# Key parts copied from SBUF to SBUF instead of through memory, in an eight-core attention and expert block

## The chip, the cores and the metric

The kernel runs on all 8 cores of one Trainium2 chip. Each core computes 256 of the 2048 rows of the output by itself; the cores exchange nothing. The metric is the device time of the slowest core in microseconds. A core has TensorE (PE), VectorE (DVE), ScalarE (ACT), GpSimd (POOL) and SyncE (SP); SP issues every DMA of this kernel, and 16 DMA engines carry the bytes.

## The reference

```python
# x: (1, 2048, 256), 16 heads of 16
q, k, v = (layernorm(x) @ W.T + b for W, b in ((Wq, bq), (Wk, bk), (Wv, bv)))   # q, k scaled by 16 ** -0.25
attn = softmax(where(causal, q @ k.T, -inf))
x = x + (attn @ v) @ Wo.T + bo
logits = layernorm(x) @ Wr                      # 8 experts, top 2, softmax over the two
x = x + sum(gate[e] * (layernorm(x) @ We[e] + be[e]) for e in range(8))
```

This is condensed from the reference. What matters here are the keys: every core needs the keys of all 2048 rows.

## The kernel before, in words

**Work and operands.** The 2048 rows are four chunks of 512 (`c`), and the 16 heads two halves of eight (`f`). A core projects all keys and values and its own 256 query rows. Scores are made in bf16 matmuls of float32 accuracy: each key and each query is split into three bf16 parts (high, middle, low), and the six products that matter are summed inside one matmul by stacking six blocks of 16 rows along the contracted axis (`RUNS`, `TERMS = 6`). The gathered key operand is `Ko`: partitions 0 to 47 hold the high part three times, 48 to 79 the middle part twice, 80 to 95 the low part once, and rows from 96 on a constant. `Qo` is the query operand laid out the same way with its own order.

**How a key item is made.** For one item `("K", c, f)` PE projects (line 482), ACT writes the high part (`split_high`, 683), DVE the rest (830), ACT the middle part (691) and POOL the low part (967), all into one of four slots (`K_SLOTS`) of `parts_k`, where partition 8d+j holds dimension d of head j. `Ko` wants dimension d on partition d of a block, with the heads side by side. This change of layout goes through memory: `store` (418) writes the 384 KB of an item to the scratch tensor `k_parts`, and when that has landed, `gather_keys` (406) reads it back in three DMAs of 48, 32 and 16 partitions with rows of 8 KB, 768 KB in all. Queries go the same way (`q_parts`, line 397), with the replicas made by a source that repeats.

**Order.** The list `ORDER` is written out by hand and every engine walks it, taking the items that are its own and waiting on semaphores. SP walks it too: it stores at each `mid` item, and gathers at certain ones. For chunk 0 and the queries these are, in order: two key stores, two query stores, the wait for the query stores, three `Qo` DMAs, then the six `Ko` DMAs of chunk 0, then the two stores of chunk 1, then their gathers and six small loads (`bo_sb` the first). Chunks 2 and 3 are gathered when both halves are there. After the last gather SP issues the expert weights `We` (442), which go into the buffer of `xT`.

**Who waits.** PE's `result` (line 509) makes the score maxima `M`. The first of them waits for the queries and for the keys of chunk 0, half 0 (`k_ops[0][0]`); half 1, chunk 1 and so on are waited for where they are first used. ACT's `split_high` waits before it reuses a slot: the keys of chunks 2 and 3 wait until the slots of chunks 0 and 1 have been read. The score matmuls (605), exponentials (729, 732), the products with the values (626) and the experts (561) follow.

Of the kernel before, what the change touches and what calls it, by code (L numbers as in the profile page):

```python
# [23 lines left out]
BF16 = mybir.dt.bfloat16  # L24
# [9 lines left out]
DH = D // H  # L34
# [7 lines left out]
FC = D // P  # L42
NT = S // P
CW = 512
NC = S // CW
# [5 lines left out]
HF = H // FC  # L51
# [6 lines left out]
PARTS = 3  # L58


RUNS = [(0, 3, 0), (1, 2, 3), (2, 1, 5)]
TERMS = sum(copies for _, copies, _ in RUNS)
# [7 lines left out]
K_SLOTS = 4  # L70
# [133 lines left out]
SPLITS = [i for i in ORDER if i[0] in ("Q", "K")]  # L204
# [3 lines left out]
K_ITEMS = [i for i in SPLITS if i[0] == "K"]  # L208
# [8 lines left out]
def build_program(nc, X, Xq, WqT, WkT, WvT, WoT, bq, bk, bv, bo, Wr, We, be, ident, sumsel, trimask, edgemask, out):  # L217
    ctx = ExitStack()
    with ctx:
        def sb(name, shape, dt=F32):  # L220
            return ctx.enter_context(nc.sbuf_tensor(name, shape, dt))

        def sem(name):
            return ctx.enter_context(nc.semaphore(name))


        q_d = nc.dram_tensor("q_parts", [PARTS, DH, HF, FC, NQ], BF16, kind="Internal").ap()
        k_d = nc.dram_tensor("k_parts", [NC, FC, PARTS, DH, HF * CW], BF16, kind="Internal").ap()

        x_sb = sb("x_sb", [P, NT, D])  # L230
        xq = sb("xq", [P, QB, D])
# [22 lines left out]
        Ko = sb("Ko", [P, NC, H, CW], BF16)  # L254
# [58 lines left out]
        pro_ready, experts_ready, copied = sem("pro_ready"), sem("experts_ready"), sem("copied")  # L313
        high_ready, rest_ready, mid_ready, low_ready = (
            sem(n) for n in ("high_ready", "rest_ready", "mid_ready", "low_ready"))
        stored = [sem(f"stored{v}") for v in range(len(SPLITS))]
        q_ops = sem("q_ops")
        k_ops = [[sem(f"k_ops{c}{f}") for f in range(FC)] for c in range(NC)]
        stream_ready, read_dve, read_act = sem("stream_ready"), sem("read_dve"), sem("read_act")
# [28 lines left out]
        def parts_of(item):  # L348

            if item[0] == "Q":  # L350
                return parts_q[:, item[1], :, :], NQ, bqk[:, 0, item[1]:item[1] + 1]
            return parts_k[:, K_ITEMS.index(item) % K_SLOTS, :, :], CW, bqk[:, 1, item[2]:item[2] + 1]

        def split_item(mid):

            return ("Q", mid[1]) if len(mid) == 2 else ("K", mid[1], mid[2])
# [3 lines left out]
        @block.sync  # L360
        def _(sp):
            xv = X.rearrange("(c t p) d -> c p t d", t=TC, p=P)

            def by_partition(w):
                return w.rearrange("(a p) n -> p a n", p=P)

            def load_x(c):
                sp.dma_start(x_sb[:, TC * c:TC * (c + 1), :], xv[c]).then_inc(x_loaded[c], 16)


            for half, loaded in enumerate((x0_half_loaded, x_loaded[0])):
                t = half * TC // 2
                sp.dma_start(x_sb[:, t:t + TC // 2, :], xv[0][:, t:t + TC // 2, :]).then_inc(loaded, 16)
            sp.dma_start(id_f[:, :], ident).then_inc(id_loaded, 16)
            sp.dma_start(xq[:, :, :], by_partition(Xq)).then_inc(xq_loaded, 16)
            sp.dma_start(wk[:, :, :], by_partition(WkT)).then_inc(wk_loaded, 16)
            for side, b in enumerate((bq, bk)):
                sp.dma_start(bqk[:, side, :], b.rearrange("(a p) -> p a", p=P),
                             allow_slow_non_contiguous=True).then_inc(wk_loaded, 16)
            sp.dma_start(wq[:, :, :], by_partition(WqT)).then_inc(wq_loaded, 16)  # L380
            load_x(1)
            sp.dma_start(wv[:, :, :], by_partition(WvT)).then_inc(wv_loaded, 16)
            for c in range(2, NC):
                load_x(c)
            sp.dma_start(tri[:, :], trimask).then_inc(masks_loaded, 16)
            sp.dma_start(edge[:, :, :], edgemask).then_inc(masks_loaded, 16)
            sp.wait_ge(ones_ready, 1)
            sp.dma_start(Ko[SR:P, :, :, :].rearrange("p c h w -> p (c h) w"),
                         ones[:, :].unsqueeze(1).broadcast_to([P - SR, NC * H, CW])).then_inc(ones_placed, 16)

            def gather_queries():

                for f in range(FC):
                    sp.wait_ge(stored[SPLITS.index(("Q", f))], 16)
                sp.wait_ge(q_frame, 1)
                for part, copies, blk in RUNS:
                    sp.dma_start(Qo[DH * blk:DH * (blk + copies), :, :, :].rearrange("p j f q -> p (j f q)"),
                                 q_d[part].rearrange("d j f q -> d (j f q)").unsqueeze(0)
                                 .broadcast_to([copies, DH, H * NQ])).then_inc(q_ops, 16)

            def gather_keys(item):

                sp.wait_ge(stored[SPLITS.index(item)], 16)
                _, c, f = item
                for _, copies, blk in RUNS:
                    sp.dma_start(Ko[DH * blk:DH * (blk + copies), c, HF * f:HF * (f + 1), :],
                                 k_d[c, f, 0:copies]).then_inc(k_ops[c][f], 16)

            def store(item):

                v = SPLITS.index(item)
                sp.wait_ge(low_ready, v + 1)
                src, w, _ = parts_of(item)
                if item[0] == "Q":
                    dst = q_d[:, :, :, item[1], :].rearrange("a d j q -> (d j) a q")
                else:
                    dst = k_d[item[1], item[2]].rearrange("a d (j q) -> (d j) a q", q=w)
                sp.dma_start(dst, src).then_inc(stored[v], 16)

            for item in ORDER:  # L420
                if item[0] == "mid":
                    store(split_item(item))
                    if item == ("mid", FC - 1):
                        gather_queries()
                        for f in range(FC):
                            gather_keys(("K", 0, f))
                    if len(item) == 3 and item[1] > 0 and item[-1] == FC - 1:
                        for f in range(FC):
                            gather_keys(("K", item[1], f))
                    if item == ("mid", 1, FC - 1):  # L430

                        sp.dma_start(bo_sb[:, :], bo.partition_broadcast(P)).then_inc(bo_loaded, 16)
                        sp.dma_start(sel[:, :, :], sumsel).then_inc(late_loaded, 16)
                        sp.dma_start(wo[:, :, :], WoT.rearrange("(g p) n -> p g n", p=P)).then_inc(late_loaded, 16)
                        sp.dma_start(wr_sb[:, :, :], by_partition(Wr)).then_inc(late_loaded, 16)
                        sp.dma_start(be_sb[:, :], be).then_inc(late_loaded, 16)
                        sp.dma_start(bv_sb[:, :], bv, allow_slow_non_contiguous=True).then_inc(late_loaded, 16)

            sp.wait_ge(copied, len(COPIED))
            sp.wait_ge(rest_ready, len(SPLITS))  # L440
            for e in range(E):
                sp.dma_start(we_sb[:, :, F * e:F * (e + 1)], We[e].rearrange("(a p) f -> p a f", p=P)).then_inc(we_loaded, 16)
            for qb in range(QB):
                sp.wait_ge(*emptied(LAST_SUMS[qb]))
                sp.dma_start(out[P * qb:P * (qb + 1), :], y[:, qb, :]).then_inc(y_stored, 16)
            sp.wait_ge(y_stored, 16 * QB)

        @block.tensor
        def _(pe):
# [45 lines left out]
            def result(item, bank):  # L495
                if item[0] == "M":
                    _, g, b, c = item
                    f = HG * g // HF
# [3 lines left out]
                        pe.wait_ge(ones_placed, 16)  # L502
                    if c == NC - 1 or g % (HF // HG) == 0 and b == 2 * c:

                        pe.wait_ge(k_ops[c][f], 16 * len(RUNS))

                    w = min(CW, KB * (b + 1) - CW * c)
                    for j in range(HG):
# [4 lines left out]
                elif item[0] == "turn":  # L513
                    _, qb, g = item
# [7 lines left out]
                elif item[0] == "D":  # L522

                    _, qb, g = item
# [4 lines left out]
                elif item[0] == "B":  # L529

                    _, qb, g = item
# [18 lines left out]
                elif item[0] == "E":  # L550
                    _, qb, e = item
# [96 lines left out]
        def _(act):  # L648
# [25 lines left out]
            def split_high(item):  # L674

                act.wait_ge(*filled(item))
                if item == SPLITS[0]:
                    act.wait_ge(wk_loaded, 48)
                if item in K_ITEMS and K_ITEMS.index(item) >= K_SLOTS:

                    act.wait_ge(stored[SPLITS.index(K_ITEMS[K_ITEMS.index(item) - K_SLOTS])], 16)
                parts, w, bias = parts_of(item)
                nc.scalar.activation(parts[:, 0, :], bank_of(item)[:, 0:w], ACT.Identity, bias=bias, scale=1.0)\  # L683
                    .then_inc(high_ready, 1)
# [385 lines left out]
```

## Time and profile before

| | |
|---|---|
| times of three runs | 175.99, 178.06, 179.10 us (median 178.06) |
| span of the profiled execution, slowest core (core 1) | 177.8 us |
| spans of the other cores | 170.2 to 173.7 us |
| busy share PE / DVE / ACT / POOL | 76% / 57% / 40% / 35% |
| chain that ended last | PE 50%, DMA 29%, DVE 6%, issue 5% |
| traffic | 19.31 MB in 15001 packets; memory read 13.13 MB, written 3.80 MB |

Only the span is listed for the profiled execution, no time of its own; the span lies within the times of the three runs, 0.3 us below their median. The trace counts from the first instruction. The span has a front part up to about 57 us, in which PE is idle for over 20 us, and a part behind it in which PE is busy nearly all the time. "Releaser" is what ended an idle time.

### The profile page before, as it was taken

The numbers are of one execution on the slowest core, as the hardware profiler recorded it, in microseconds if no ns is written. First come the engines' busy times: TensorE is split into PE (matmuls) and PEld (weight loads), VectorE is DVE, ScalarE is ACT, GpSimd is POOL, SyncE is SP. The second block draws the span as 40 slices with busy tenths as digits, with TensorE's granted clock in tenths as the row PEclk, the third lists the DMA queues.
The fourth block names the chain that finished last, engine by engine and source line by source line (L and its number), as shares of the span: only waits on it lengthen the run. The fifth ranks groups of instructions, "written<-read, shape, count | busy, mean of one in ns | idle before, by whom it ended". The sixth has DMA issues, their size and how long they took to land.

```text
span 177.8 us, 4452 instructions; the slowest of 8 cores (170.2 to 177.8 us)
## 1 busy us (share of the span) xinstructions
PE 135.3 (76%) x1780; PEld 88.7 (50%) x1780; DVE 100.5 (57%) x291; ACT 70.3 (40%) x142; POOL 61.5 (35%) x133
## 2 busy tenths in 40 slices
PE   3839999900000999799695559999999999998993
PEld 1235657600000353365353437676676587776771
DVE  5396469680000395856494616777978831135893
ACT  2032765410000043267453424673855777710100
POOL 2212086590000005466853806236155063441000
PEclk9965999996555599999999957999999999999999
DMA  4799999159971199989699960000000000000000
GB/s 137 211 263 255 191 194 266 28 116 164 126 206 63 52 194 166 241 160 186 192 186 178 266 209 0 4 4 0 4 4 4 0 4 4 7 0 4 18 11 30
DMA packets 15001, 19.31 MB, mean 109 GB/s; under 512 B 2077, under 2 KB 13989, under 8 KB 14117
## 3 DMA queue, kind: packets, MB, share of 16 engines
q1 hardware_dynamic: 14981, 19.03, 48.4%
q8 instruction: 14, 0.23, 0.5%
q14 instruction: 6, 0.05, 0.1%
HBM read 13.13 MB, written 3.80 MB: 95 GB/s over the span
## 4 chain that ended last, share of the span: by engine, by line
PE 50%; DMA 29%; DVE 6%; issue 5%; ACT 4%; SPq 3%; POOL 3%; DVEq 0%; ACTq 0%
DMA Ko<-k_parts 15%; PE OB L626 10%; PE ST L605 8%; PE ST L482 7%; PE ST L561 6%; PE MB L509 6%; DMA k_parts<-parts_k 5%; DMA q_parts<-parts_q 4%; DMA xq<-in_Xq 4%; PE MB L533 2%; POOL parts_k L967 2%; DVE pm L869 2%; PE OB L561 2%; PE ST L465 1%; PE MB L528 1%
## 5 line engine op out<-in xcount | busy, mean ns | idle before, releaser
L509 PE MATMUL MB<-Ko,Qo 128*32 128x512 bf16 (+1 forms) x320 | 26.9, 374 | 27.0 <-DMA Ko<-k_parts 22.9
L869 DVE TENSOR_REDUCE pm<-MB 128x1 f32<-128x512 f32 x48 | 31.6, 686 | 13.8 <-PE MB L509 13.6
L874 DVE CUSTOM_DVE_ANT_0 junk<-MB,tri 128x256 bf16<-128x256 f32 (+1 forms) x32 | 17.2, 552 | 30.6 <-PE MB L509 30.5
L729 ACT ACTIVATE x_sb<-ST 128x512 f32<-128x512 f32 (+3 forms) x64 | 22.8, 408 | 21.4 <-PE ST L605 20.7
L626 PE MATMUL OB<-x_sb,Vg 128*32 128x128 f32 (+7 forms) x768 | 25.6, 252 | 1.6 <-issue 1.3
L605 PE MATMUL ST<-Qo,Ko 128*128 128x128 bf16 (+7 forms) x384 | 25.3, 208 | 0.7 <-issue 0.7
L509 PEld LDWEIGHTS MB<-Ko,Qo 128*32 128x32 bf16 x320 | 8.5, 98 | 34.4 <-issue 31.1
L605 PEld LDWEIGHTS ST<-Qo,Ko 128*128 128x128 bf16 x384 | 20.4, 102 | 9.4 <-issue 7.6
L985 POOL TENSOR_SCALAR x_sb<-x_sb 128x128 f32<-128x128 f32 x32 | 16.8, 526 | 20.0 <-ACT x_sb L729 19.6
L967 POOL TENSOR_TENSOR parts_k<-rest,parts_k 128x512 bf16<-128x512 f32 x8 | 9.1, 1155 | 34.9 <-ACT parts_k L691 34.9
L732 ACT ACTIVATE x_sb<-ST 128x1024 f32<-128x1024 f32 x16 | 16.2, 1024 | 7.4 <-PE ST L605 7.2
L626 PEld LDWEIGHTS OB<-x_sb,Vg 128*32 128x32 f32 x768 | 16.0, 111 | 5.6 <-issue 2.2
L683 ACT ACTIVATE parts_k<-ST,bqk 128x512 bf16<-128x512 f32 x8 | 5.5, 686 | 33.6 <-PE ST L482 33.6
L482 PE MATMUL ST<-xT,wk 128*128 128x512 f32 x32 | 18.0, 701 | 0.5 <-ACT xT L672 0.5
L986 POOL TENSOR_TENSOR x_sb<-x_sb,edge 128x128 f32<-128x128 f32 x32 | 14.6, 455 | 2.7
L960 POOL TENSOR_TENSOR rs<-ve,neg_half 128x4 f32<-128x4 f32 (+2 forms) x7 | 5.9, 843 | 22.4 <-DVE ve L783 22.4
L491 PE MATMUL ST<-wv,xT 128*128 128x256 f32 x56 | 13.2, 385 | 0.0
L561 PE MATMUL ST<-xT 128*128 128x256 f32 x48 | 12.0, 387 | 0.0
L491 PEld LDWEIGHTS ST<-wv,xT 128*128 128x128 f32 x56 | 10.3, 190 | 2.6 <-issue 1.4
L482 PEld LDWEIGHTS ST<-xT,wk 128*128 128x128 f32 x32 | 6.7, 224 | 8.6 <-issue 8.5
L561 PEld LDWEIGHTS ST<-xT 128*128 128x128 f32 x48 | 8.7, 190 | 1.3
L465 PE MATMUL ST<-id_f,x_sb 128*128 128x128 f32 x32 | 5.1, 313 | 4.1 <-ACT x_sb L654 3.6
(102 smaller groups left out, 156.7 us busy)
## 6 DMA issues: line engine op xcount, KB each, us to landing
k_parts<-parts_k SPq DMA_DIRECT2D x8, 384.0 KB, 8.9
Ko<-k_parts SPq DMA_DIRECT2D x8, 384.0 KB, 7.7
Ko<-ones SPq DMA_DIRECT2D x1, 2048.0 KB, 19.7
Ko<-k_parts SPq DMA_DIRECT2D x8, 256.0 KB, 8.4
xT<-in_We SPq DMA_DIRECT2D x8, 256.0 KB, 9.7
x_sb<-in_X SPq DMA_DIRECT2D x3, 512.0 KB, 8.2
Ko<-k_parts SPq DMA_DIRECT2D x8, 128.0 KB, 9.6
x_sb<-in_X SPq DMA_DIRECT2D x2, 256.0 KB, 2.9
```

Source lines behind the costliest of these rows:

```text
L482: last = nc.tensor.matmul(bank, wk[:, a, P * f:P * (f + 1)], xT[:, a, CW * c:CW * (c + 1)], start=(a == 0), stop=(a == FC - 1))
L491: last = nc.tensor.matmul(bank[:, D * t:D * (t + 1)], xT[:, a, row:row + P], wv[:, a, :], start=(a == 0), stop=(a == FC - 1))
L509: last = nc.tensor.matmul(bank[BQ * j:BQ * (j + 1), 0:w], Qo[:, (HG * g + j) % HF, f, BQ * b:BQ * (b + 1)], Ko[:, c, HG * g + j, 0:w], sta ...
L561: last = nc.tensor.matmul(bank[:, 0:F], xT2[:, qb, a, :], we_sb[:, a, F * e:F * (e + 1)], start=(a == 0), stop=(a == FC - 1))
L605: last = nc.tensor.matmul(ST[n % 2][:, k, j, 0:P - q0], Ko[:, (kt + k) // TC, h, row:row + P], Qo[:, h % HF, h // HF, P * qb + q0:P * (qb ...
L626: last = nc.tensor.matmul(OB[VW * j:VW * (j + 1), q0:P], Vg[:, kt + k, slot_of(g, j), :], probs[:, n % P_SLOTS, k, j, 0:P - q0], start=(kt ...
L729: last = nc.scalar.activation(probs[:, n % P_SLOTS, k, :, 0:w], ST[n % 2][:, k, :, 0:w], ACT.Exp, scale=SCALE)
L732: last = nc.scalar.activation(probs[:, n % P_SLOTS, :, :, :], ST[n % 2][:, :, :, :], ACT.Exp, scale=SCALE)
L869: nc.vector.tensor_reduce(first, bank[:, 0:w], AX.X, ALU.max).then_inc(read_dve, 1)
L874: nc.vector.tensor_tensor_reduce(out=junk[:, k % M_RING, 0:w], in0=bank[:, 0:w], in1=tri[:, CW - w:CW], scale=1.0, scalar=NEG, op0=ALU.add ...
L985: link(nc.gpsimd.tensor_scalar(block_, block_, BIG, None, ALU.min))
L986: nc.gpsimd.tensor_tensor(block_, block_, edge[:, :, :], ALU.mult).then_inc(mask_done, 1)
```

## The change

The scratch tensor `k_parts` and the key stores go. `gather_keys` waits for the low part instead of the store, and copies each part from `parts_k` straight into each block of 16 partitions of `Ko`: six DMAs an item, 48 in all, of 128 KB each. PE and ACT count six DMAs where PE counted three, and ACT's wait for a slot is for the copies out of it. The place of the gathers in SP's order stays.

```diff
-        k_d = nc.dram_tensor("k_parts", [NC, FC, PARTS, DH, HF * CW], BF16, kind="Internal").ap()
...
-        stored = [sem(f"stored{v}") for v in range(len(SPLITS))]
+        stored = {SPLITS.index(i): sem(f"stored{i[1]}") for i in SPLITS if i[0] == "Q"}
...
             def gather_keys(item):
 
-                sp.wait_ge(stored[SPLITS.index(item)], 16)
                 _, c, f = item
+                sp.wait_ge(low_ready, SPLITS.index(item) + 1)
+                src, w, _ = parts_of(item)
                 for _, copies, blk in RUNS:
-                    sp.dma_start(Ko[DH * blk:DH * (blk + copies), c, HF * f:HF * (f + 1), :],
-                                 k_d[c, f, 0:copies]).then_inc(k_ops[c][f], 16)
+                    for part in range(copies):
+                        sp.dma_start(Ko[DH * (blk + part):DH * (blk + part + 1), c, HF * f:HF * (f + 1), :],
+                                     src[:, part, :]).then_inc(k_ops[c][f], 16)
 
             def store(item):
...
-                if item[0] == "Q":
-                    dst = q_d[:, :, :, item[1], :].rearrange("a d j q -> (d j) a q")
-                else:
-                    dst = k_d[item[1], item[2]].rearrange("a d (j q) -> (d j) a q", q=w)
+                dst = q_d[:, :, :, item[1], :].rearrange("a d j q -> (d j) a q")
                 sp.dma_start(dst, src).then_inc(stored[v], 16)
 
             for item in ORDER:
                 if item[0] == "mid":
-                    store(split_item(item))
+                    if len(item) == 2:
+                        store(split_item(item))
...
-                        pe.wait_ge(k_ops[c][f], 16 * len(RUNS))
+                        pe.wait_ge(k_ops[c][f], 16 * TERMS)
...
-                    act.wait_ge(stored[SPLITS.index(K_ITEMS[K_ITEMS.index(item) - K_SLOTS])], 16)
+                    _, c, f = K_ITEMS[K_ITEMS.index(item) - K_SLOTS]
+                    act.wait_ge(k_ops[c][f], 16 * TERMS)
```

SP's queue before, from the key stores of chunk 0 to the gathers of chunk 1; `stored0`, `stored1`, `stored4`, `stored5` are the stores of the keys of chunks 0 and 1, `stored2` and `stored3` those of the queries:

```order
L418 DMA k_parts<-parts_k 128x3x512 [waits low_ready] x2
L418 DMA q_parts<-parts_q 128x3x256 [waits low_ready] x2
L397 DMA Qo<-q_parts 48x1x4096 [waits q_frame,stored3,stored2]
L397 DMA Qo<-q_parts 32x1x4096
L397 DMA Qo<-q_parts 16x4096
L406 DMA Ko<-k_parts 48x4096 [waits stored0]
L406 DMA Ko<-k_parts 32x4096
L406 DMA Ko<-k_parts 16x4096
```

The same stretch of SP's queue in the changed kernel, in which `stored0` and `stored1` are now the two query stores:

```order
L416 DMA q_parts<-parts_q 128x3x256 [waits low_ready] x2
L396 DMA Qo<-q_parts 48x1x4096 [waits q_frame,stored1,stored0]
L396 DMA Qo<-q_parts 32x1x4096
L396 DMA Qo<-q_parts 16x4096
L407 DMA Ko<-parts_k 16x8x512 [waits low_ready]
L407 DMA Ko<-parts_k 16x8x512 x5
L407 DMA Ko<-parts_k 16x8x512 [waits low_ready]
L407 DMA Ko<-parts_k 16x8x512 x5
L407 DMA Ko<-parts_k 16x8x512 [waits low_ready]
L407 DMA Ko<-parts_k 16x8x512 x5
L407 DMA Ko<-parts_k 16x8x512 [waits low_ready]
L407 DMA Ko<-parts_k 16x8x512 x5
```

The key stores are gone from ahead of the queries, the keys still stand behind the queries, and the 24 copies of chunks 0 and 1 now stand in one row with no wait for a landing between them.

ACT's queue at the key items of chunks 2 and 3, where `split_high` reuses a slot:

```order
-L683 ACTIVATE parts_k<-ST,bqk 128x512 [waits stored4,pro_ready]
-L683 ACTIVATE parts_k<-ST,bqk 128x512 [waits stored5,pro_ready]
-L672 ACTIVATE Vg<-ST 128x16x2x16 [waits pro_ready]
+L683 ACTIVATE parts_k<-ST,bqk 128x512 [waits k_ops10,pro_ready]
+L683 ACTIVATE parts_k<-ST,bqk 128x512 [waits k_ops11,pro_ready]
+L671 ACTIVATE Vg<-ST 128x16x2x16 [waits pro_ready]
```

ACT waits here for the copies of chunk 1 instead of its stores, with the value copy and all later work of ACT behind that wait.

## Rows read from the trace of the kernel before

**Rows 1.** The cores: span, mean granted TensorE clock.

```profile
core 0: 170.2 us, clock 0.920
core 1: 177.8 us, clock 0.903
core 5: 173.3 us, clock 0.919
```

**Rows 2.** The chain of waits of core 1 in time order: start, us, what.

```profile
36.84 20.59 DMA Ko<-k_parts
57.57 1.04 PE MB L509 x12
...
78.52 9.65 DMA k_parts<-parts_k
...
89.03 6.96 DMA Ko<-k_parts
```

**Rows 3.** Timeline of SP's queue: start, us, engine, line, DMA, tiles, count.

```profile
25.40 1.35 SPq L418 DMA_DIRECT2D q_parts<-parts_q  x2
33.80 2.08 SPq L397 DMA_DIRECT2D Qo<-q_parts  x3
35.93 2.95 SPq L406 DMA_DIRECT2D Ko<-k_parts  x6
38.93 0.97 SPq L418 DMA_DIRECT2D k_parts<-parts_k  x2
60.34 2.81 SPq L406 DMA_DIRECT2D Ko<-k_parts  x6
...
68.56 1.49 SPq L418 DMA_DIRECT2D k_parts<-parts_k  x2
90.94 7.67 SPq L442 DMA_DIRECT2D xT<-in_We  x8
```

**Rows 4.** Timeline of PE: where each group of keys is first used.

```profile
57.57 1.04 PE L509 MATMUL MB<-Ko,Qo 128*32 128x256 bf16 x12 [21.66 <-DMA Ko<-k_parts]
61.92 0.72 PE L509 MATMUL MB<-Ko,Qo 128*32 128x512 bf16 x12
68.75 0.72 PE L509 MATMUL MB<-Ko,Qo 128*32 128x256 bf16 x12
96.12 0.52 PE L509 MATMUL MB<-Ko,Qo 128*32 128x256 bf16 x8 [1.23 <-DMA Ko<-k_parts]
104.21 0.61 PE L509 MATMUL MB<-Ko,Qo 128*32 128x512 bf16 x2 [3.49 <-issue]
```

**Rows 5.** Stretches of core 1: us, busy times, PE clock, DMA share, GB/s.

```profile
16.00:26.00 10.00, 10.00 (x34) 5.53 (x33) 5.69 (x19) 5.87 (x12) 3.52 (x4) 0.94 1.10 195
26.00:31.00 5.00, 4.87 (x23) 3.95 (x21) 4.89 (x10) 2.85 (x6) 3.27 (x3) 1.00 0.99 262
34.00:36.00 2.00, 1.91 (x5) 0.58 (x4) 1.48 (x4) 0.65 (x2) 2.00 (x2) 1.00 0.13 12
36.00:38.00 2.00, 0.00 (x0) 0.00 (x0) 2.00 (x2) 0.64 (x1) 1.94 (x2) 1.00 0.15 49
38.00:44.00 6.00, 0.00 (x0) 0.00 (x0) 1.49 (x4) 0.00 (x0) 1.77 (x10) 0.75 1.05 179
44.00:50.00 6.00, 0.00 (x0) 0.00 (x0) 0.00 (x0) 0.00 (x0) 0.00 (x0) 0.50 0.98 155
44.00:46.00 2.00, 0.00 (x0) 0.00 (x0) 0.00 (x0) 0.00 (x0) 0.00 (x0) 0.50 1.03 111
54.00:56.00 2.00, 0.00 (x0) 0.00 (x0) 0.00 (x0) 0.00 (x0) 0.00 (x0) 0.50 0.18 69
76.00:84.00 8.00, 7.89 (x85) 4.97 (x85) 4.63 (x12) 5.91 (x12) 5.19 (x13) 1.00 0.99 183
```

**Rows 6.** The landings of Ko's six DMAs, issued from 35.9 and from 88.2.

```profile
DMA to landing us min/median/max: 7.5/12.0/21.1
...
DMA to landing us min/median/max: 5.0/7.5/9.7
```

**Rows 7.** Waits of all engines: engine, line, waited for, us, times, longest.

```profile
POOL xb L1012 <- DMA bo_sb<-in_bo: 3.5, 1, 3.5
```

## The prediction

> **What bounds the kernel now.** I read the cores first: core 1 ends last at 177.8 us, and the others lie at 170 to 174 [rows 1]. Then the chain of waits, which shows where the keys stand on the path. There are two places. The large one is 20.59 us of a `Ko` DMA, after which PE starts the first maxima at 57.57 us, having stood idle for 21.66 us [rows 2, 4]. The other is the last chunk: its store takes 9.65 us and its gather ends at 96.0, where PE waits 1.23 us [rows 2, 4]. From 57.57 on, PE, DVE and ACT hand work to each other in a fixed order, so I take what happens behind the first maxima to move with them, us for us. The question is therefore when the first keys land.
>
> The timeline of SP shows what leads there: the query stores are issued from 25.40, SP issues the queries' gathers at 33.80 when those stores have landed, and the six `Ko` DMAs of chunk 0 from 35.93 [rows 3]. The stretches say what the DMA engines then do [rows 5]. While only the three query copies run (34 to 38) the share is 0.13 to 0.15, some 2.3 engines of 16. From 38 to 50 all are busy. At 54 to 56 the share is 0.18 again, 2.9 engines at 69 GB/s, or 24 GB/s each. The same few engines that began with the queries are still at it, and the keys' share of those engines waits behind. That is why the `Ko` DMAs of this moment land after up to 21.1 us where undisturbed ones need 9.7 [rows 6]. So **the first keys wait for the query gather on a few slow engines**, not for their own store, which was issued before the query stores and has landed before SP gets past the wait for those.
>
> By the Trainium skill ("DMA: Bandwidth & Descriptors", section "Why a DMA increments its semaphore by 16 and not by 1") a DMA uses the largest number of engines up to 16 that divides the outer dimension of both sides. That gives the query copies, whose source repeats 3 times and 2 times, 3 and 2 engines, as the share of 0.13 to 0.18 bears out, and the new key copies (128 rows to 16) all 16, which no row here can show.
>
> I take from the shares that a slow engine has 16+16+1 query rows of 8 KB, 270 KB, 11.3 us alone at 24 GB/s. It took from 33.80 to 57.43 less 2.0 us for six key rows (49 KB), which is 21.6 us. Up to 38 it moved little: 12 and 49 GB/s for 2 us each make 122 KB, 41 KB an engine. Alone again from 50 to 55.4 it moved 130 KB. So 99 KB were left for 38 to 50: 8 GB/s. **Beside 16-engine traffic into `Ko` a slow engine has a third of its speed.**
>
> **The change, part by part.**
>
> 1. *Key stores of chunk 0 gone.* They stood ahead of the query stores, two of 384 KB, 786 KB. At the 262 GB/s of 26 to 31 [rows 5] that is 3.0 us; nothing is gained if another tail keeps the query stores, which also wait for their low parts until 26. I take **-2.5 us**, between 0 and -3.0: queries gathered from 31.3.
>
> 2. *The query gather on the slow engines.* Its bytes stay. It starts at 31.3 and moves its 41 KB until 35.4, when the first key copies arrive (they are issued at 31.3+2.08, and took 2 us to move before). 229 KB are left. Before, the heavy traffic beside it was 12 us: the gathers of chunk 0 and the stores of chunk 1, after which SP waited until 60.34 [rows 3]. Now 24 copies, 3.14 MB, follow with no wait between them, all into `Ko`. SP needs 0.47 us for each issue (2.81 us for six, rows 3), so SP does not limit them below 279 GB/s. Their rate has two bounds: 183 GB/s as in the gather of chunk 2 (48, 32 and 16 partitions mixed), and 111 GB/s, the stretch 44 to 46, in which all engines are busy at the lowest rate [rows 5]. The bytes of both chunks then take 17.2 to 28.3 us, those of chunk 0 alone 8.6 to 14.2. Taking 17.2 us: 138 KB in it at 8 GB/s, the other 91 KB at 24 GB/s in 3.8, so the queries end at 35.4+17.2+3.8 = 56.4 instead of 55.4. With step 1 in it that is **+1.0 us**. I take the upper rate with both chunks because the two leanings against each other (a lower rate, and SP being held when an engine's backlog grows, as in its 7.67 us for eight loads in rows 3) about cancel.
>
> 3. *Chunk 0, half 0 on the slow engines.* The same 49 KB, but in 1 KB pieces. The copy of the constant into 32 partitions moved 195 GB/s with all 16 engines [rows 5], 12.2 GB/s each: 4.0 us instead of 2.0. Bounds: 24 GB/s (no loss) and 111/16 = 6.9 GB/s (7.1 us). **+2.0 us.** First maxima at 60.4 instead of 57.4, **+3.0 us** in all.
>
> 4. *Half 1 and chunk 1.* Half 1 is used 4.6 us after the first maxima and lands 4.0 after them; chunk 1 is used at +11.2 [rows 4] and its halves follow 4 us apart: +8 and +12, the second not used before +20. Nothing, and the same for ACT's new wait on the copies of chunk 1, which needs them at +11.3 and +13.9 where half 1 lands at +12; behind that wait stands all of ACT, and if the copies came 5 us later these would go straight to the end.
>
> 5. *Chunks 2 and 3.* The store and its landing (9.65 us) go. Chunk 3 is ready 20.95 us after the first maxima and is used at 94.89, after +37.3: 16.4 us for six issues (2.8 us), 7.1 us at 111 GB/s and a landing of at least 5.0 [rows 6]. That fits, so the wait of 1.23 us ends: **-1.2 us**. Late next is the DVE, which drains the maxima. The wait of POOL for `bo_sb`, 3.5 us [rows 7], stays: that load still stands behind the gathers of chunk 1.
>
> 6. *SP and the rest.* 48 issues instead of 32 add 16 x 0.47 = 7.5 us to SP, 2.8 us of them ahead of the keys of half 1, all covered by the slow engines; without that cover they would cost 2.8. The 3.49 us in which PE waits for its instructions at 104 [rows 4], beside the expert weights issued from 90.94 [rows 3], I leave: those weights come as close behind the last copies as before. The matmuls and their clock stay as they are.
>
> Sum: 177.8 - 2.5 + 3.5 + 2.0 - 1.2 = **179.6 us**, where 3.5 is step 2 without step 1 (1.0 + 2.5). The span stands 0.3 us under the median of the runs, so this is the forecast for the time too.
>
> **A rule that speaks against the change.** The trace has 111 GB/s as its lowest rate with all engines busy [rows 5]. The Trainium skill ("SBUF — State Buffer", section "Door 1: The DMA port swizzle") states that a block of 16 partitions is reached through 4 of 16 ports, about 109 GB/s, and 32 to 64 through 8; and that two transfers at once are not joined. Every new copy is such a block. If the rule holds for all of them, step 2 has the lower rate and the outcome is the second rival below.
>
> **The rivals.**
>
> *A, less contention, faster.* If the slow engines are disturbed only by chunk 0, at 183 GB/s, because SP is held or the copies aim at other partitions than the queries, the queries end at 35.4 + 8.6 (69 KB) + 160 KB at 24 GB/s (6.7) = 50.7, and 49 KB at 24 GB/s bring the first maxima to 52.7: -4.7, and 177.8 - 4.7 - 1.2 = 171.9 us. For it: in 50 to 56 the slow engines ran free. Against: both chunks now go at once.
>
> *B, the copies are slow, slower than before.* At 111 GB/s both chunks disturb the queries for 28.3 us, in which all 229 KB go at 8 GB/s: the queries end at 63.7, the 49 KB take 4.0 to 7.1, first maxima at 67.7 or later: +10.3, and 177.8 + 10.3 - 1.2 = 186.9 us. It is more than 2% slower from first maxima at about 62.4 us on. For it: the row of 111. Against: while the gather of chunk 2 ran, with 16-partition DMAs in it, the mean was 183.
>
> *C, the keys become the quick part and only their store counts.* If the first keys did not hang on the queries at all but on their own round trip, they would land some 10 us earlier, at 47, and the time be 166 us. Against it stands the share of 0.18 up to 57.
>
> *D, it does not do what it says.* The layout would still pass through memory. Then memory reads would stay at 13.1 MB; 8 x 768 KB less make 6.8 MB. The changed order of SP leaves no such path, so I give it nothing.
>
> **How the numbers follow.** A measurement of this kernel can tell about 2%, 3.6 us, from no change: faster is below 174.5, slower above 181.6. The forecast, with first maxima between 55.4 and 62.4, has 0.39. A and what lies towards it have 0.24, C 0.02, B and what lies towards it 0.35; a partial B is likely since step 2 has the most of its unknowns on that side. The range reaches to A at 171.9, rounded to 172, and most of the way to B, to 186; beyond it I leave 0.1 on either side. Faster 0.26, same 0.39, slower 0.35. The forecast's own range is 175 to 181.
>
> **What would show it.** No `k_parts`; memory read near 6.8 MB. The query gather issued at 31 to 31.5 (step 1). PE's first maxima at 60 to 61, after a DMA share near 0.2 just before (steps 2, 3); if they start before 55 A was right, after 63 B. No wait for `Ko` at the last chunk (step 5). In stretches with only key copies the rate tells 183 from 111. I am wrong if PE waits at a place other than the first maxima, at the keys of chunk 1 above all, or if ACT stands before line 683.

## The result and the profile after

The changed kernel takes 184.81 us (184.39 to 185.40) against 177.03 us for the kernel before: a ratio of 1.045, interval 1.037 to 1.053. It is slower. The forecast was 179.6 us, also slower but within 2%; the time lies in the range of 172 to 186, between the forecast and the second rival. "Within 2%" had the largest chance, 0.39; "slower", which came, had 0.35. Executions in which the cores of a die ran longer at a lower clock are in the medians of this document and left out of its ratios.

The cores, which answer to rows 1. Here all eight are alike, where before one stood 4 us above the rest:

```profile
core 0: 179.9 us, clock 0.898
core 1: 181.9 us, clock 0.900
...
core 3: 182.6 us, clock 0.889
...
core 5: 178.8 us, clock 0.884
```

Two lines of the page: the traffic of memory, and the new copies (count, size, median time to landing).

```profile
HBM read 6.84 MB, written 0.66 MB: 41 GB/s over the span
...
Ko<-parts_k SPq DMA_DIRECT2D x48, 128.0 KB, 7.4
```

The change does what it says: 6.3 MB less are read from memory and 3.1 MB less written. SP's queue on core 3, the answer to rows 3:

```profile
24.98 0.99 SPq L416 DMA_DIRECT2D q_parts<-parts_q  x2
30.68 2.55 SPq L396 DMA_DIRECT2D Qo<-q_parts  x3
33.29 33.24 SPq L407 DMA_DIRECT2D Ko<-parts_k  x24
66.57 0.88 SPq L431 DMA_DIRECT2D bo_sb<-in_bo  x1
...
76.51 17.40 SPq L407 DMA_DIRECT2D Ko<-parts_k  x24
94.03 9.16 SPq L441 DMA_DIRECT2D xT<-in_We  x8
```

The queries are gathered 3.1 us earlier than before, at 30.68. But the 24 copies of chunks 0 and 1 take SP 33.24 us, where 24 issues of 0.47 us would be 11.3. The chain of waits shows where it stands (start, us, what; between these lines stand pauses of 0.04 us and, ahead of the last, two issues more):

```profile
36.51 0.71 SPq L407
...
37.27 6.91 SPq L407
...
44.22 4.72 SPq L407
...
48.99 2.20 SPq L407
...
52.50 17.45 DMA Ko<-parts_k
```

From the seventh copy on a single issue takes 6.91, 4.72 and 2.20 us. PE of core 3, the answer to rows 4 (in brackets the idle time before the group, and what ended it):

```profile
63.88 1.04 PE L508 MATMUL MB<-Ko,Qo 128*32 128x256 bf16 x12 [27.68 <-DMA Ko<-parts_k]
...
70.09 0.51 PE L508 MATMUL MB<-Ko,Qo 128*32 128x256 bf16 x8 [1.57 <-DMA Ko<-parts_k]
...
104.24 0.44 PE L604 MATMUL ST<-Qo,Ko 128*128 128x112 bf16 x3 [5.32 <-issue]
```

First maxima at 63.88 instead of 57.57; a new wait of 1.57 us where half 1 is first used; none for the last chunk; and 5.32 us of `issue`, in which the profile shows nothing that PE waits for. I read it as a wait for instructions: one of the few packets of the instruction queue, 16 KB, runs at 100.8 inside this idle time (98.9 to 104.2) and takes 1.67 us. The profile itself doesn't name it. The stretches, which answer to rows 5 (us, busy times, PE clock, DMA share, GB/s):

```profile
36.00:44.00 8.00, 0.20 (x1) 0.00 (x0) 3.08 (x5) 0.00 (x0) 3.43 (x11) 0.77 0.97 99
44.00:52.00 8.00, 0.00 (x0) 0.00 (x0) 0.00 (x0) 0.00 (x0) 0.00 (x0) 0.50 0.29 76
52.00:58.00 6.00, 0.00 (x0) 0.00 (x0) 0.00 (x0) 0.00 (x0) 0.00 (x0) 0.50 0.77 115
58.00:64.00 6.00, 0.12 (x4) 0.15 (x8) 0.00 (x0) 0.18 (x1) 0.00 (x0) 0.50 1.04 142
...
78.00:102.00 24.00, 19.96 (x289) 11.87 (x288) 16.71 (x41) 11.86 (x27) 13.92 (x35) 0.99 1.11 131
```

Two readings. With key copies the engines are full and move 131 GB/s (78 to 102; 130 up to 94, before the first expert weights are issued behind them), not the 183 of the gathers through memory. And from 44 to 52 the share is 0.29: SP is held, the slow engines work on, and most engines have nothing: 0.29 of 16 are 4.6 engines. Rival A counted on that idle time as a relief for the slow engines; the maxima came later all the same.

**The sum, core 1 before against core 3 after.** First maxima +6.3, half 1 +1.6, last chunk -1.2 [rows 4], make +6.7; the span grew by 4.8. Of the 1.9 us given back, 1.2 are likely PE's wait of 1.21 us before line 520 on core 1, which is gone. The profile puts it down to DVE, but what PE uses there comes from POOL, which finished it at 75.36, behind the addition that had waited for `bo_sb` [rows 7]:

```profile
73.11 1.28 POOL L1012 TENSOR_TENSOR xb<-xq,bo_sb 128x512 f32<-128x512 f32 x1 [3.46 <-DMA bo_sb<-in_bo]
```

```profile
75.51 0.22 PE L520 MATMUL MB<-id_b,mparts 128*3 128x128 bf16 x1 [1.21 <-DVE pm L874]
```

The rest I have not followed. The waits for instructions on core 1 before (5.5 us in all) were the exception: its other cores had 0.4 to 2.1. Now all cores have 4.0 to 5.5. Core against core the spans grew more, from a median near 173 to one near 180. The profiled time of the changed kernel is 184.39, 1.8 us over its span.

### The profile page after: what moved, and what is told of

Its sections match the earlier page's. It is cut to its first block, busy times and chain, and to the rows that moved or that the text cites. A ratio compares the mean times of both kernels' runs of the same rounds, so it can differ in the third digit from the quotient of the medians.

```text
span 182.6 us, 4468 instructions; the slowest of 8 cores (178.8 to 182.6 us)
## 1 busy us (share of the span) xinstructions
PE 134.5 (74%) x1780; PEld 88.6 (49%) x1780; DVE 100.6 (55%) x291; ACT 70.2 (38%) x142; POOL 61.8 (34%) x133
## 4 chain that ended last, share of the span: by engine, by line
PE 51%; DMA 16%; SPq 12%; DVE 8%; issue 6%; ACT 3%; POOL 2%; DVEq 0%
PE OB L625 11%; SPq L407 10%; DMA Ko<-parts_k 10%; PE ST L604 9%; PE MB L508 7%; PE ST L560 6%; PE ST L481 5%; DMA xq<-in_Xq 4%; DVE pm L869 4%; DMA q_parts<-parts_q 3%; PE ST L490 2%; PE MB L532 2%; PE OB L560 2%; PE MB L527 1%; SPq L396 1%
## 5 line engine op out<-in xcount | busy, mean ns | idle before, releaser
L508 PE MATMUL MB<-Ko,Qo 128*32 128x512 bf16 (+1 forms) x320 | 26.9, 378 | 30.5 <-DMA Ko<-parts_k 29.2
L625 PE MATMUL OB<-x_sb,Vg 128*32 128x128 f32 (+7 forms) x768 | 25.2, 252 | 0.3 <-ACT O_sb L719 0.2
L683 ACT ACTIVATE parts_k<-ST,bqk 128x512 bf16<-128x512 f32 x8 | 5.5, 686 | 41.0 <-DMA Ko<-parts_k 34.2
L481 PE MATMUL ST<-xT,wk 128*128 128x512 f32 x32 | 17.5, 687 | 0.5 <-ACT xT L671 0.5
L490 PE MATMUL ST<-wv,xT 128*128 128x256 f32 x56 | 14.5, 412 | 0.0
L490 PEld LDWEIGHTS ST<-wv,xT 128*128 128x128 f32 x56 | 11.2, 205 | 2.9 <-issue 1.3
L464 PE MATMUL ST<-id_f,x_sb 128*128 128x128 f32 x32 | 4.6, 291 | 4.5 <-ACT x_sb L653 4.5
```

Of the source, the lines that this page charges most:

```text
L481: last = nc.tensor.matmul(bank, wk[:, a, P * f:P * (f + 1)], xT[:, a, CW * c:CW * (c + 1)], start=(a == 0), stop=(a == FC - 1))
L490: last = nc.tensor.matmul(bank[:, D * t:D * (t + 1)], xT[:, a, row:row + P], wv[:, a, :], start=(a == 0), stop=(a == FC - 1))
L508: last = nc.tensor.matmul(bank[BQ * j:BQ * (j + 1), 0:w], Qo[:, (HG * g + j) % HF, f, BQ * b:BQ * (b + 1)], Ko[:, c, HG * g + j, 0:w], sta ...
L625: last = nc.tensor.matmul(OB[VW * j:VW * (j + 1), q0:P], Vg[:, kt + k, slot_of(g, j), :], probs[:, n % P_SLOTS, k, j, 0:P - q0], start=(kt ...
```

## The experiments

Three questions: what delays the first keys, what makes the copies slow, and what PE's wait for instructions hangs on. One number serves throughout: the time from the issue of the query gather to the first maxima, read on all eight cores. Before it is 23.1 to 24.4 us, after 31.1 to 33.2.

### One part of the change each: `direct0` and `direct123`

```diff
-                sp.wait_ge(stored[SPLITS.index(item)], 16)
+                if c == 0:    # direct0; "c > 0" in direct123
+                    # the copies of the change, from parts_k; no store
+                else:
+                    # wait for the store, gather from k_parts as before
```

> One part of the change alone: only chunk 0 is copied from SBUF to SBUF, chunks 1 to 3 go through memory as before. Theory S with its loss at chunk 0 (12 small copies queued behind the queries and traffic beside them): first maxima at 60 to 64 us, time 180 to 186 us, like the whole change. If instead the second chunk's copies right behind do the harm, first maxima at 57 us or earlier and 175 to 178 us.

> The other part alone: chunk 0 goes through memory as before, chunks 1 to 3 are copied from SBUF to SBUF. Theory S with its loss at chunk 0: first maxima near 58 us, no wait for keys at the last chunk, time 174 to 178 us. If the copies of chunk 1 do the harm by disturbing the query gather, first maxima at 61 us or later and time above 180 us.

`direct0`: 179.83 us, ratio 1.013 (1.006 to 1.020). `direct123`: 184.45 us, ratio 1.045 (1.036 to 1.054), as slow as the whole change. PE's first maxima in the two:

```profile
59.95 1.04 PE L519 MATMUL MB<-Ko,Qo 128*32 128x256 bf16 x12 [25.08 <-DMA Ko<-parts_k]
```

```profile
65.58 1.05 PE L519 MATMUL MB<-Ko,Qo 128*32 128x256 bf16 x12 [29.95 <-DMA Ko<-k_parts]
```

From the query gather to the first maxima: 27.1 to 28.6 us in `direct0`, 29.1 to 30.8 in `direct123`. So against the 23.7 before, the copies of chunk 0 alone add about 4, those of chunk 1, which come behind and are not waited for at that point, about 6, and both 8.5. The expectation of `direct123` by the theory (loss at chunk 0) missed, and `direct0` (first maxima at 57.0 to 60.5 us) falls between its two branches, of 60 or later and of 57 or earlier. The second branch of `direct123` holds: **traffic of a later chunk slows the engines on which the first keys wait.** `direct123` also has no earlier query gather to offset it (34.80 on this core), so it is no better than the whole.

### The slow engines taken away: `q16_after` and `q16_before`

```diff
                 for part, copies, blk in RUNS:
-                    sp.dma_start(Qo[DH * blk:DH * (blk + copies), :, :, :].rearrange("p j f q -> p (j f q)"),
-                                 q_d[part].rearrange("d j f q -> d (j f q)").unsqueeze(0)
-                                 .broadcast_to([copies, DH, H * NQ])).then_inc(q_ops, 16)
+                    for i in range(copies):
+                        sp.dma_start(Qo[DH * (blk + i):DH * (blk + i + 1), :, :, :].rearrange("p j f q -> p (j f q)"),
+                                     q_d[part].rearrange("d j f q -> d (j f q)")).then_inc(q_ops, 16)
```

> The changed kernel, but the query gather (three DMAs whose source repeats 3, 2 and 1 times) is issued as six DMAs of 16 rows each, same bytes. Theory S (the first keys wait behind the query gather on two or three slow engines, and SP is held by their backlog): the query gather, issued near 30.7 us, lands within 8 us, the 24 key copies are issued in about 12 to 20 us instead of 33, first maxima at 44 to 48 us instead of 63.9, time 165 to 170 us. Rival R (the new key copies are slow by themselves, whatever the queries do): 1.57 MB at the 131 GB/s of the changed kernel's late stretch need 12 us a chunk, SP stays held, first maxima not before 55 us, time above 175 us.

> The kernel before with the same split of the query gather into six DMAs of 16 rows. Theory S: first maxima at 43 to 46 us instead of 57.4, time 163 to 168 us, so this small edit brings over 5% without the change, and the change on top of it decides by its own merit: the two kernels of this pair within 2% of each other. Rival R: the kernel before is bound by the keys' own store and gather; first maxima not before 52 us, time above 172 us.

173.81 us, ratio 0.985 (0.973 to 0.997), on the changed kernel; 171.13 us, ratio 0.972 (0.963 to 0.981), on the kernel before. SP and PE of `q16_after`:

```profile
31.17 2.66 SPq L397 DMA_DIRECT2D Qo<-q_parts  x6
33.88 15.54 SPq L407 DMA_DIRECT2D Ko<-parts_k  x24
```

```profile
45.91 1.05 PE L508 MATMUL MB<-Ko,Qo 128*32 128x256 bf16 x12 [10.61 <-DMA Ko<-parts_k]
```

The same bytes in six DMAs without a repeating source: first maxima 18 us earlier (43.6 to 46.3 us over the cores, 44.3 to 49.3 in `q16_before`), and SP held for 15.5 us instead of 33.2. Theory S holds for what delayed the keys. Its times missed: 173.8 us where 165 to 170 were expected, and 171.1 for 163 to 168. In `q16_before` the last maxima wait again, and two more places do:

```profile
59.28 0.72 PE L509 MATMUL MB<-Ko,Qo 128*32 128x256 bf16 x12 [1.69 <-DMA Ko<-k_parts]
...
66.41 0.22 PE L520 MATMUL MB<-id_b,mparts 128*3 128x128 bf16 x1 [1.59 <-POOL mparts L979]
...
89.63 0.83 PE L509 MATMUL MB<-Ko,Qo 128*32 128x256 bf16 x8 [3.03 <-DMA Ko<-k_parts]
```

These make 6.3 us where there were 2.4 (the 1.23 of rows 4 and the 1.21 above), and behind the first maxima the span is 123.0 us long (168.6 - 45.6) instead of 120.2. Work behind a mark moves with it only as long as the next chunk's transfers do. With the slow engines gone the change still shows no gain: its ratio is 1.3% above that of the kernel before with the same edit, though the intervals overlap. By themselves both are too close to 2% to be called faster.

### The block of 16 partitions or the small pieces: `mem16`

```diff
                 for _, copies, blk in RUNS:
-                    sp.dma_start(Ko[DH * blk:DH * (blk + copies), c, HF * f:HF * (f + 1), :],
-                                 k_d[c, f, 0:copies]).then_inc(k_ops[c][f], 16)
+                    for part in range(copies):
+                        sp.dma_start(Ko[DH * (blk + part):DH * (blk + part + 1), c, HF * f:HF * (f + 1), :],
+                                     k_d[c, f, part]).then_inc(k_ops[c][f], 16)
```

> The kernel before, keys through memory as before, but each gather in six DMAs of 16 partitions with rows of 8 KB instead of three DMAs of 48, 32 and 16. It separates the two things that are new about the copies. Theory P (a block of 16 partitions is what is slow): the gathers of chunks 2 and 3 run at 110 to 140 GB/s instead of 183, first maxima at 59 to 62 us, time 178 to 183 us. Rival B (the 1 KB pieces are what is slow): 170 to 185 GB/s, first maxima at 57 to 58 us, time 175 to 178 us.

Stretches inside the gathers of chunks 2 and 3, and below them one of the gather of chunk 3 in the kernel before:

```profile
82.00:92.00 10.00, 9.59 (x145) 5.94 (x143) 6.45 (x18) 6.47 (x16) 7.26 (x18) 1.00 1.02 137
97.00:103.00 6.00, 1.16 (x27) 0.59 (x24) 0.58 (x2) 1.03 (x2) 0.97 (x2) 0.80 0.98 134
```

```profile
90.00:96.00 6.00, 4.05 (x99) 2.45 (x92) 3.87 (x8) 3.11 (x9) 3.31 (x7) 1.00 1.01 190
```

134 and 137 GB/s from memory in 8 KB rows, 131 from SBUF in 1 KB pieces, 183 to 190 in DMAs of 48, 32 and 16 partitions. Theory P: **the destination of 16 partitions is the price**, the pieces and the source hardly matter for the rate. `mem16` also makes six DMAs of 128 KB of every three larger ones, so a fixed price of each DMA is a rival. The packets speak against it: the engines are as busy in both kernels (0.98 to 1.02, before 0.99 to 1.01), and one row of 8 KB takes 0.94 to 0.95 us on average in these stretches of `mem16`, where it takes 0.69 to 0.70 in those of the kernel before. The rows themselves are slower. The Trainium skill ("SBUF — State Buffer", section "Door 1: The DMA port swizzle") has such a block at about 109 GB/s; back to back in different blocks the traces give a fifth to a quarter more. From the query gather to the first maxima it took 25.2 to 26.7 us, between 23.7 before and 27.7 in `direct0`. The median of its times is 188.2 us against 176.0 (lowest 184.25), without an interval and above the 178 to 183 expected. What adds the rest I have not followed, though the last chunk alone now has PE wait 3.8 to 5.7 us; I use only the rates and marks.

### The wait for instructions: `we_late`

```diff
             sp.wait_ge(rest_ready, len(SPLITS))
+            sp.wait_ge(exp_done, 14)
             for e in range(E):
```

> The changed kernel with one wait more: SP issues the expert weights only when the first 14 exponential units are done (near 112 us) instead of right behind the last key copies. In the changed kernel PE waits 4.0 to 5.3 us for its instructions near 100 us on every core, against a median of 1 us before. Theory W (the key copies run late and slowly into the stretch where PE needs instructions, and the weights behind them fill the engines as well): without the weights the wait falls to 0 to 2 us and the time from 184.8 to 180 to 182 us. Rival K (the key copies of chunk 3 alone hold the instruction fetch up): the wait stays at 4 to 5 us and the time at 184 to 185 us.

184.25 us, ratio 1.048 (1.039 to 1.057). Rival K: the weights are issued after the stretch, and the wait stays, 3.9 to 5.0 us over the cores:

```profile
104.13 0.44 PE L605 MATMUL ST<-Qo,Ko 128*128 128x112 bf16 x3 [4.93 <-issue]
```

Over the runs: with chunks 1 to 3 copied directly PE waits 4 to 7 us for instructions (`direct123` 4.0 to 5.8, `q16_after` 3.7 to 7.0, `slots6` below 5.6 to 7.5), with chunk 0 alone 0 to 2.0 (`direct0`). In `mem16`, at the same slow rate but in 8 KB rows, it is 0 to 3.1. So it is not the weights, and the low rate alone does not explain it. But `keysfirst` below, which copies the same chunks, has 0 to 5.6, and `q16_before`, with all keys through memory, 0 to 4.9. The copies of the late chunks make the wait likelier and longer; what else decides it, and whether the 1 KB pieces count, stays open.

### ACT's new wait: `slots6`

```diff
-K_SLOTS = 4
+K_SLOTS = 6    # on top of q16_after
```

> The changed kernel with the query gather in six DMAs of 16 rows and, beside that, six slots for the key parts instead of four: ACT no longer waits for the copies of chunk 0 before the keys of chunk 2, nor for those of chunk 1 before the keys of chunk 3, but only for chunk 0. With four slots these waits add to 24 us on ACT, and the one at 65.3 us (4.88 us) has PE waiting behind it. Theory (they are one of the reasons why the split pair has the changed kernel 1.3% behind): 171 to 173 us against 173.8 with four slots. Rival (ACT's waits only overlap what PE waits for anyway, and the fetch of instructions near 90 us is what is lost): within 0.5 us of 173.8, PE's waits for instructions still 4 to 6 us.

175.14 us, ratio 0.984 (0.971 to 0.998), against 0.985 with four slots. What ACT waited for ahead of line 683, in the changed kernel, in `q16_after` and in `slots6` (us, times, longest):

```profile
ACT parts_k L683 <- DMA Ko<-parts_k: 34.2, 2, 28.7
```

```profile
ACT parts_k L683 <- DMA Ko<-parts_k: 24.4, 4, 12.0
```

```profile
ACT parts_k L683 <- PE ST L481: 25.1, 7, 15.9
```

The wait for DMAs is gone, a wait for PE of the same size stands in its place, and nothing is won, against 171 to 173 us expected. So with the split gather this wait costs nothing, since what it covers waits for PE in any case. For the changed kernel itself, with its 34.2 us, that is likely but was not run.

### Versions that beat both: `keysfirst`, `first0`, `first00`, `qdirect_before`, `both00`

The direct copy needs no round trip, but in the change it is issued behind the wait for the query stores. `keysfirst` has the split query gather and puts half 0 into that wait:

```diff
-                        gather_queries()
-                        for f in range(FC):
-                            gather_keys(("K", 0, f))
+                        gather_keys(("K", 0, 0))
+                        gather_queries()
+                        gather_keys(("K", 0, 1))
```

> The changed kernel with the query gather in six DMAs of 16 rows, and the copies of chunk 0, half 0 issued ahead of the query gather, where they fill the time in which SP waits for the query stores; half 1 behind it. The DMA engines are full from 33 us on in the kernel with the split gather alone, whose first maxima are at 44 to 46 us. Theory (the sum of bytes at 120 to 130 GB/s sets the time): first maxima 3 us earlier, at 41 to 43 us, time 169 to 172 us against 173.8. Rival (half 1, which PE and ACT wait for, and the copies behind it set the time): no more than 1 us gained.

164.58 us, ratio 0.949 (0.941 to 0.958), though the two medians by themselves give 0.935 (164.58 against 175.96), so that its size is less certain than the interval says: first maxima at 36.5 to 40.7 us, more than the 3 us earlier that were expected, and the time below the 169 to 172 expected. SP issues the six copies in time that was a wait:

```profile
23.79 0.99 SPq L416 DMA_DIRECT2D q_parts<-parts_q  x2
24.83 3.87 SPq L407 DMA_DIRECT2D Ko<-parts_k  x6
31.03 2.66 SPq L397 DMA_DIRECT2D Qo<-q_parts  x6
```

`first0` does this with chunk 0 only copied directly, `first00` with half 0 only, the rest through memory.

> Only chunk 0 is copied from SBUF to SBUF, half 0 ahead of the query gather (six DMAs of 16 rows) and half 1 behind it; chunks 1 to 3 go through memory. Theory: the direct copy pays where it fills the time of a memory round trip and costs where it runs beside other work, so first maxima at 37 to 41 us as with the whole change in this order, but PE's wait for instructions near 85 us falls from up to 5.6 us to 1 to 3 us and ACT does not wait for chunk 1; time 158 to 162 us against 164.6. Rival: the later chunks' store and landing cost as much as their slow copies did, time within 2 us of 164.6.

> The same with only half 0 of chunk 0 copied from SBUF to SBUF, six DMAs in all ahead of the query gather; its other half is stored behind the query stores and gathered with the rest through memory. Theory (the copies into 16 partitions at 130 GB/s are the price, the wait for the query stores the only free time): first maxima at 37 to 41 us, half 1 in time at the 183 GB/s of the wide gathers, 157 to 161 us, no slower than with all of chunk 0 copied. Rival: half 1 lands late behind the queries and its own store, a wait of PE of 2 us or more at half 1, over 162 us.

163.34 us and 165.63 us, neither with an interval, on a chip where the kernel before took 178.98. PE's wait for instructions is 0 to 4.5 and 0.4 to 4.8 us. The three are within about 2 us of each other, which these runs do not separate, so nothing is seen here of a cost of the later direct copies. Both expectations of the time missed, 158 to 162 for `first0`, whose rival (within 2 us of 164.6) holds, and 157 to 161 for `first00`, whose rival has the time right but not the reason: half 1 has no wait of 2 us on any core.

`qdirect_before` turns the idea round: the queries are copied directly, the keys go through memory as before.

```diff
+                for f in range(FC):
+                    for part, copies, blk in RUNS:
+                        for i in range(copies):
+                            sp.dma_start(Qo[DH * (blk + i):DH * (blk + i + 1), :, f, :],
+                                         parts_q[:, f, part, :]).then_inc(q_ops, 16)
```

> The idea of the change used for the queries instead of the keys: parts_q is copied from SBUF to SBUF in 12 DMAs of 64 KB (16 engines each), the keys go through memory as in the kernel before. No query store, no landing to wait for, no slow engines. Theory: the copies are issued from 26 us and land near 36 us, the keys of chunk 0 behind them near 41 us; first maxima 40 to 43 us, time 164 to 169 us, the fastest so far. Rival (512-byte pieces into 16 partitions run at half the rate of 1 KB pieces): query copies until 44 us, first maxima at 48 us, time above 171 us.

164.33 us, ratio 0.927 (0.918 to 0.935). First maxima at 39.0 to 42.1 us, about as expected: no query store, no landing of one to wait for, no slow engines. As in the change, SBUF-to-SBUF copies take the place of a store and its gather, but here on the path that was awaited. `both00` adds half 0 of chunk 0 ahead of these copies:

```diff
+                        gather_keys(("K", 0, 0))     # six copies from parts_k
                         gather_queries()             # twelve copies from parts_q
```

> The two gains together: queries copied from SBUF to SBUF (12 DMAs), half 0 of chunk 0 copied from SBUF to SBUF ahead of them, half 1 and chunks 1 to 3 through memory. Theory (bytes into blocks of 16 partitions at 130 GB/s set the time): 768 KB of keys and 768 KB of queries from 29 us on need 12 us, first maxima at 39 to 42 us, the time 161 to 165 us, no more than 2 us better than the queries alone (164.3). Rival (the landing of the key store still held the queries-alone version, in which DMA share was 0.64 ahead of the first maxima): first maxima at 37 us or earlier and 160 us or less.

162.69 us, ratio 0.917 (0.909 to 0.925), the lowest ratio that was measured, though its interval overlaps that of `qdirect_before`. The time is in the range expected, the first maxima up to 2.5 us earlier than the 39 to 42 expected. What PE waits for:

```profile
39.20 0.62 PE L518 MATMUL MB<-Ko,Qo 128*32 128x256 bf16 x12 [2.95 <-DMA Qo<-parts_q]
...
46.21 0.83 PE L518 MATMUL MB<-Ko,Qo 128*32 128x256 bf16 x8 [4.15 <-DMA Ko<-k_parts]
...
81.21 0.53 PE L518 MATMUL MB<-Ko,Qo 128*32 128x256 bf16 x8 [2.41 <-DMA Ko<-k_parts]
```

The first maxima are at 36.5 to 39.7 us, 17 to 21 us ahead of the kernel before core by core, and now wait for the queries; on this core half 1 is late next, with 4.15 us (0 to 4.15 over the cores).

## Why the prediction was right or wrong

**What bounds the kernel: right, and shown.** The first keys waited behind the query gather on a few slow engines. `q16_before` and `q16_after` take those away and bring the first maxima some 11 and 18 us forward (medians over the cores) with the same bytes.

**Step 1, key stores gone, -2.5 us: right.** The gather was issued at 30.68, against 31.3 expected; over the cores it moved from about 33.5 to about 30.6.

**Steps 2 and 3, where the size was missed.** Forecast for both: 29.1 us from the query gather to the first maxima. Measured: 33.2 on the profiled core, 31.1 to 33.2 on all. The trace can split it, since in this stretch only the query rows move in packets of 8 KB: the last of the 96 ends at 57.5, and the first maxima start at 63.9.

*Step 2* had the queries end at 56.4, 25.1 us behind their gather; they took 26.9. Its size came out nearly right by luck. From 36 to 58 the engines moved 99, 76 and 115 GB/s and not the 183 that the step took, and SP was held for longer than assumed, so that the slow engines had stretches without new traffic beside them (share 0.29). The two leanings did about cancel, as the step said, but nothing in its working weighed one against the other.

*Step 3* is the term that was mis-sized. The 49 KB of half 0 that are left for a slow engine were to take 4.0 us; the first maxima came 6.3 us behind the queries, which is 7.8 GB/s, near the lower bound of 6.9 and not the 12.2 taken. The reason given, the 1 KB pieces, is a small part of it at most: in `direct0`, with the same pieces but no chunk 1 behind, the last query row ends at 57.2 (25.9 us behind its gather) and the maxima follow 2.8 us later. What the step left out is the copies of chunk 1, which SP issued as soon as it could and which filled all engines: 142 GB/s from 58 to 64, 8.9 an engine. That chunk 1 counts, `direct123` shows too.

**Step 4, half 1 and chunk 1, nothing: wrong on half 1,** by 1.57 us of PE. It was to land 4.0 us behind half 0 and came 6.1 behind: the same low rate, and SP issuing the last of its copies only after 51 us. The prediction had named a wait at another place than the first maxima, and ACT standing before line 683, as signs of being wrong; both came. ACT's new wait was looked for at chunk 1 and came at chunk 0 (34.2 us in two waits); that it costs nothing `slots6` shows for the kernel with the split gather.

**Step 5, last chunk, -1.2 us: right** in what it names. Left out was that `bo_sb`, which was said to stay late, comes in time when everything else is later.

**Step 6, instructions left as they are: wrong.** All cores now wait 4.0 to 5.5 us, nearly all of it at one place. The profiled core of before had 5.5 us already, so its own profile hid the cost; the other seven had 0.4 to 2.1. Reading one core, and the slowest, made an exception look like the rule. The expert weights, beside which the prediction saw this wait, have no part in it in the changed kernel (`we_late`).

**The forecast against the rivals.** Direction right, size 3 us short in the span and 2 more between span and time. The outcome lies between the forecast and rival B, past B's own point of 62.4 us for the first maxima. B had the low rate right (131 GB/s in a full stretch, where it took 111) but not the way: its queries end at 63.7, the measured ones at 57.5. Rival A had a half of the truth: SP being held spared the slow engines, and chunk 1 cost the queries only 1 us (26.9 against 25.9 in `direct0`). But its rates were wrong, and with chunk 0 alone the first maxima stand 27.1 to 28.6 us behind the gather, where A had 21.4.

## What to carry to other kernels

A store and its landing that are not on the path are worth nothing, and the transfers put in their place can cost what *is* on the path: ask which DMA engines the awaited transfer runs on and what the new traffic puts beside it. Here the share of busy engines, 0.18 in the stretch ahead of the end of the wait, pointed to a fault that was worth repairing when the change was not: a repeating source that left a copy on two or three of 16 engines. A direct copy into narrow blocks of partitions is slow but early. It pays in a time in which the queue only waits. As a stream beside a transfer that is awaited it costs (`direct123`); what it costs once that is out of the way, these runs do not separate from nothing.

## What the runs showed that was not expected

- Copies into 16 partitions back to back move 131 GB/s from SBUF in 1 KB pieces and 134 to 137 from memory in 8 KB rows; wider ones 183 to 190.
- The backlog of a few engines holds SP: single issues of 6.91 and 4.72 us, 24 issues in 33.24 us while the engines' share was 0.29 from 44 to 52; with the slow engines gone the 24 take 15.54 us.
- PE's wait in `issue`, read as one for instructions, is about 4 us and more on every core beside a long stream of 128 KB copies, whether or not other loads follow it; `keysfirst`, with 0 to 5.6 us, is the exception.
